# Attention on four row tiles of TensorE, with the next batch's self attention inside the masked one, and slot lists built from one-hots

## The edit

Scores are computed twice. First with queries on partitions ("S"), only for the row maxima, which DVE reduces two heads at a time; then with keys on partitions ("T"), with the negated maximum added by a fourth matmul, so that ACT's exponential leaves the probabilities in the layout that the value product takes. Each of these matmuls contracts 32 rows and is placed on one of four row tiles, one for each head; no stacks are made by DMA. The causal mask is a product with a bf16 identity in S and an affine select by GpSimd in T. The four key blocks of the probabilities are added by DVE, and one product with ones for each head sums over the keys. The order of steps is one list, sorted by a nominal time for each step with a table of fixed shifts (`SHIFT`, 200 or so lines); in it the four self attention units of batch b+1 stand between the second and third masked units of batch b. The batches are unrolled. Wv and Wo share one pair of buffers and are loaded again in each batch from split copies in DRAM. The slot lists are made by DVE comparisons and fp32 matmuls of one-hots, and stay in SBUF. The expert and last phases keep their steps, apart from the table load.

```diff
+def unit_order():
+    order = [(0, 0, g) for g in range(NC_)]
+    for b in range(B):
+        ahead = [(b + 1, 0, g) for g in range(NC_)] if b + 1 < B else []
+        order += [(b, 1, 0), (b, 1, 1)] + ahead + [(b, 1, 2), (b, 1, 3)]
+    return order
...
+Q_BLOCKS = (((3, 0, S),), ((2, 0, S - P), (0, S - P, P)), ((1, 0, 2 * P),))
+K_BLOCKS = (((0, 0, S),), ((1, 0, S - P), (3, S - P, P)), ((2, 0, 2 * P),))
...
+        pair = [ctx.enter_context(nc.psum_tensor(f"pair{i}", [P, 2, 512], F32)) for i in range(PAIRS)]   # PAIRS = 3
+        o_bank = ctx.enter_context(nc.psum_tensor("o_bank", [P, S], F32))
+        misc = ctx.enter_context(nc.psum_tensor("misc", [P, 512], F32))
...
 # TensorE
-                    nc.tensor.matmul(s_bank[n % 4][:, 0:cols], stack["q", buf][:, j, qi * P:(qi + 1) * P],
-                                     stack["k", buf][:, j, 0:cols], start=True, stop=True).then_inc(scored, 1)
-                elif kind == "probsT":
-                    transposed(b, step, [probs[n % PROBS][:, kb * P:(kb + 1) * P] for kb in range(qi + 1)])
+                elif kind == "S":
+                    for qi, at, width in Q_BLOCKS[i]:
+                        for q_half, k_half in (("hi", "hi"), ("hi", "lo"), ("lo", "hi")):
+                            for j in range(HG):
+                                rows = slice(j * DH, (j + 1) * DH)
+                                nc.tensor.matmul(banks[j][:, at:at + width], part["q", q_half, n % 3][rows, qi * P:(qi + 1) * P],
+                                                 part["k", k_half, n % 3][rows, 0:width],
+                                                 start=(at == 0 and q_half == k_half), stop=False,
+                                                 skip_group_check=True, tile_position=(j * DH, 0))
+                    for j in range(HG):
+                        last = nc.tensor.matmul(..., ident_bf[:, :], above, start=False, stop=True, skip_group_check=True)
+                elif kind == "turn":
+                    transposed(bank, [max_cols[:, qi, :] for qi in range(NT)]).then_inc(misc_filled, 1)
+                elif kind == "T":
+                    for kb, at, width in K_BLOCKS[i]:
+                        for p in range(4):
+                            for j in range(HG):
+                                left_op = pick[rows, :] if p == 3 else part["k", ("hi", "hi", "lo")[p], n % 3][rows, cols]
+                                right_op = (maxT[n % 2] if p == 3 else part["q", ("hi", "lo", "hi")[p], n % 3])[rows, S - width:S]
+                                last = nc.tensor.matmul(banks[j][:, at:at + width], left_op, right_op, ...,
+                                                        skip_group_check=True, tile_position=(j * DH, 0))
+                elif kind == "denom":
+                    for j in range(HG):
+                        last = nc.tensor.matmul(bank[j * DH:(j + 1) * DH, :], ones[:, 0:DH], p0[n % 2][:, j, :], ...,
+                                                tile_position=(0, j * DH))
+                elif kind == "slot":
+                    for k in range(CHOICES):
+                        last = nc.tensor.matmul(bank[:, 0:P], rows[:, k, :], cols[:, k, :], ...)
...
 # ScalarE
-                    act.activation(probs[n % PROBS][:, 0:cols], s_bank[n % 4][:, 0:cols], ACT.Exp,
-                                   bias=neg_max[g % 2][:, qi, j:j + 1], scale=-1.0,
-                                   accum_out=denom[g % 2][:, qi, j:j + 1]).then_inc(exped, 1)
+                    for h in range(2):
+                        act.wait_ge(t_filled, n * 6 + i * 2 + h + 1)
+                        act.activation(probs[i][n % 2][:, heads(h), :], pair_of("T", n, i, h)[:, :, 0:width], ACT.Exp,
+                                       scale=SCALE).then_inc(exped, 1)
...
 # VectorE
-                    dve.tensor_tensor_reduce(s, s, mask[:, S - cols:S], -SCALE, first, ALU.add, ALU.min,
-                                             neg_max[g % 2][:, qi, j:j + 1]).then_inc(maxed, 1)
+                        for qi, at, width in Q_BLOCKS[i]:
+                            last = dve.tensor_reduce(neg_max[n % 2][:, qi, heads(h)], pair_of("S", n, i, h)[:, :, at:at + width], AX.X, ALU.max,
+                                                     negate=True)
+                elif kind == "sum":
+                    dst = p0[n % 2][:, :, P:S] if i == 0 else p0[n % 2][:, :, 2 * P:S]
+                    dve.tensor_tensor(dst, dst, p13[n % 2][:, :, 0:S - P] if i == 0 else p2[:, :, :], ALU.add).then_inc(summed_dve, 1)
+                    if i:
+                        dst = p0[n % 2][:, :, S - P:S]
+                        dve.tensor_tensor(dst, dst, p13[n % 2][:, :, S - P:S], ALU.add).then_inc(summed_dve, 1)
...
 # GpSimd
-                pool.wait_ge(slots_free / tokens_stored ...)
-                for t in range(NT):
-                    for j in range(TOPK):
-                        pool.indirect_dma_start(table, ..., ids[:, t:t + 1], None, ...)
+                elif kind == "T":
+                        for at in ((0, S - P) if i == 1 else (0,)):
+                            corner = dst[:, heads(h), at:at + P]
+                            last = pool.affine_select(out=corner, in_=corner, compare_op=ALU.is_ge, fill=0.0, ...)
```

More of the change, by code:

```diff
@@ L45 @@
 BIG = 3.0e38
[L46 to L87, removed]
@@ L90, in batch_steps @@
[L90 to L113, removed]
@@ L116 @@
[L116 to L125, removed]
@@ L128, in copies_first @@
[L128 to L147, removed]
@@ L151 @@
[L151 to L165, removed]
+UNITS = B * 2 * NC_
+WHOLE = 1.5 * 2 ** 23
@@ new lines, with split, unit, slot_start @@
+SLOT_PARTS = 8
+CHOICES = NT * TOPK // SLOT_PARTS
+SLOT = 12.0
+GAP = 24.0
+def unit_order():
[4 more added lines that the diff above has]
+    return order
+ORDER = unit_order()
+UNIT = {u: n for n, u in enumerate(ORDER)}
+def split(n):
+    return ORDER[n]
+def unit(b, a, g):
+    return UNIT[b, a, g]
+def slot_start(n):
+    return n * SLOT + (GAP if n >= NC_ else 0.0)
@@ new lines, in timeline, with put @@
+def timeline():
+    at = []
+    def put(pos, kind, n, i=0):
+        at.append((pos + shift(kind, n, i), len(at), (kind, n, i)))
+    for i, pos in enumerate((-34.0, -33.0, -18.0, -8.5)):
+        put(pos, "w", i)
+    for b in range(B):
+        a0, a3 = slot_start(unit(b, 0, 0)), slot_start(unit(b, 0, NC_ - 1))
+        b0, b3 = slot_start(unit(b, 1, 0)), slot_start(unit(b, 1, NC_ - 1))
+        early = -40.0 if b == 0 else slot_start(unit(b - 1, 1, 0)) - 6.0
+        put(early + 0.5, "load_x", b)
+        put(early + 1.5, "xstat", b)
+        put(early + 4.5, "xnorm", b)
+        for c in range(NC_):
+            put(-32.0 + 3.0 * c if b == 0 else early + 8.0 + 3.0 * c, "xT", b, c)
+        for t in range(NT):
+            put(a0 + (1.6, 5.5, 9.5, 13.5)[t] if b == 0 else a0 - 3.0 + 4.0 * t, "v", b, t)
+        put(a0 + 3.0, "zero", b)
+        put(a0 + 16.0, "load_wo", b)
+        put(-39.0 if b == 0 else a0 + 26.0, "residual", b)
+        gap = a3 + SLOT
+        put(gap + 15.0, "load_ctx", b)
+        for p in range(2):
+            put(gap + 17.6 + 0.4 * p, "projA", b, p)
+            put(gap + 17.8 + 0.4 * p, "projB", b, p)
+        put(gap + 18.4, "norm1", b)
+        put(b0 + 3.5, "blocks", b)
+        for t in range(NT):
+            put(b0 + 6.0 + 2.0 * t, "suffix", b, t)
+        if b + 1 < B:
+            put(gap + 19.5, "load_wv", b + 1)
+        put(b3 + 32.0, "stat2", b)
+        put(b3 + 34.5, "norm2", b)
+        for t in range(NT):
+            put(b3 + 36.5 + 2.5 * t, "x2T", b, t)
+            put(b3 + 37.8 + 2.5 * t, "lg", b, t)
+        put(b3 + 48.8, "logits", b)
+        put(b3 + 52.8, "places", b)
+        for n in range(SLOT_PARTS):
+            put(b3 + 54.0 + (2.5 if b + 1 < B else 0.6) * n, "slot", b, n)
+            if b + 1 < B or n == SLOT_PARTS - 1:
+                put(b3 + 54.05 + (2.5 if b + 1 < B else 0.6) * n, "collect", b, n)
+    put(-8.0, "store_w", 0)
+    put(-7.9, "store_w", 1)
+    for u in range(UNITS):
+        b, a, g = split(u)
+        x = slot_start(u)
+        y = x + SLOT
+        if u == 0:
+            put(-17.0, "k", u)
+            put(-16.0, "q", u)
+        elif a == 1 and g == 0:
+            put(x - 2.0, "k", u)
+            put(x - 1.0, "q", u)
+        else:
+            put(x - 9.0, "k", u)
+            put(x - 5.0, "q", u)
+        for i in range(3):
+            put(x + 4.0 * i, "S", u, i)
+            put(y + 2.0 + 4.0 * i, "T", u, i)
+            put(y + 6.4 + 4.0 * i, "pv", u, i)
+        put(x + 9.4, "max", u)
+        put(x + 10.8, "turn", u)
+        put(y + 10.6, "sum", u, 0)
+        put(y + 15.0, "sum", u, 1)
+        put(y + 14.7, "out", u)
+        put(y + 17.0, "denom", u)
+        if a == 0:
+            put(y + 17.1, "norm", u)
+            put(max(y + 17.5, slot_start(unit(b, 0, NC_ - 1)) + 1.0 + 0.1 * g), "oT", u)
+        else:
+            put(x + 15.0, "tail", u)
```

(154 more changed lines are left out.)

1159 lines of the change are left out of this document (639 added, 520 removed), and 67 rows, old and new, of the table SHIFT.

## The computation

```python
x = _layernorm(x + _L0_attn_ref(x, ...))          # Xn@Wq, Xn@Wk, Xn@Wv, causal softmax, @Wo
x = _layernorm(x + _L0_xattn_ref(x, ctx, ctx))    # softmax(where(causal, qk/sqrt(32), -10000)) v
...
probs = softmax(xf @ router_weight)
topw, topi = top_k(probs, 8)
# the first CAP = 256 tokens of each expert, in order, go through its gate, up and down matrices
x = _layernorm(x + _L0_ffn_ref(x, ...))
```

## Baseline

| | |
|---|---|
| time, median of 3 runs | 1682.48 us (1680.35 to 1693.06) |
| the profiled execution: time, span | 1686.17 us, 1684.6 us |
| PE, weight load, DVE, ACT, POOL busy | 1280.7, 1035.1, 1009.1, 900.6, 702.0 us |
| mean granted TensorE clock | 0.873 |
| PE busy from 1080 to 1660 us (experts), DMA share there | 501.76 us, 0.96 |

### One profiled run, no edit

The page is one execution under the profiler, slowest core; times in us unless marked ns, Lnnn a source line. Parts: engine busy times, 40 slices in busy tenths (PEclk is TensorE's granted clock), DMA queues, the critical chain, the costliest instruction groups (busy, mean ns, idle before and its releaser), DMA issues. The chain is left out here.

```text
span 1684.6 us, 30684 instructions
## 1 busy us (share of the span) xinstructions
PE 1280.7 (76%) x9288; PEld 1035.1 (61%) x9288; DVE 1009.1 (60%) x2404; ACT 900.6 (53%) x2070; POOL 702.0 (42%) x698
## 2 busy tenths in 40 slices
PE   5777787778777787777777761099999999999960
PEld 4565556555456565456665541098888888888850
DVE  4364576364676364675564762077777777777746
ACT  3363563463563463563562650077777777777740
POOL 2010321720321720321721323656767767777644
PEclk9799779798879788899899875599999999999985
DMA  7230413230413230413331211379999999999968
GB/s 228 64 96 16 120 39 103 67 98 11 117 42 106 63 94 16 116 42 109 82 85 32 74 28 53 102 215 273 275 280 281 281 278 277 274 274 284 278 129 299
DMA packets 117306, 240.07 MB, mean 143 GB/s; under 512 B 27152, under 2 KB 33040, under 8 KB 117136
## 3 DMA queue, kind: packets, MB, share of 16 engines
q1 hardware_dynamic: 79568, 156.63, 30.6%
q0 software_dynamic: 37568, 81.36, 20.4%
HBM read 134.95 MB, written 52.63 MB: 111 GB/s over the span
## 5 line engine op out<-in xcount | busy, mean ns | idle before, releaser
L823 ACT ACTIVATE probs<-s_bank,neg_max 128x384 f32<-128x384 f32 (+3 forms) x512 | 268.0, 526 | 173.5 <-DVE neg_max L932 166.7
L640 PE MATMUL ring<-ident,probs 128*128 128x128 f32 x1280 | 272.1, 322 | 113.9 <-ACT probs L823 112.0
L1141 POOL DMA_INDIRECT residual_sum<-y,slots x128 | 240.4, 1878 | 126.6 <-ACT y L1254 107.1
L640 PEld LDWEIGHTS ring<-ident,probs 128*128 128x128 f32 x1280 | 171.4, 159 | 175.3 <-issue 85.2
L691 PE MATMUL s_bank<-stack_k,stack_q 96*128 96x384 f32 (+3 forms) x512 | 227.9, 463 | 27.5 <-DMA stack_q<-part_q_lo 11.3
L1168 PE MATMUL ps_gu<-exT_hi,gu_hi 128*128 128x256 f32 x768 | 223.5, 291 | 0.0
L1168 PE MATMUL ps_gu<-exT_hi,gu_lo 128*128 128x256 f32 x768 | 218.2, 284 | 0.0
L1168 PE MATMUL ps_gu<-exT_lo,gu_hi 128*128 128x256 f32 x768 | 218.1, 284 | 0.0
L1282 DVE TENSOR_TENSOR gu_lo<-gu,gu_hi 128x1536 fp32r<-128x1536 f32 x64 | 112.5, 1758 | 173.8 <-ACT gu_hi L1217 173.8
L932 DVE CUSTOM_DVE_ANT_0 s_bank<-s_bank,mask,least 128x128 f32<-128x128 f32 (+3 forms) x256 | 137.6, 555 | 75.3 <-PE s_bank L691 73.0
L932 DVE CUSTOM_DVE_ANT_0 s_bank<-s_bank,mask 128x128 f32<-128x128 f32 (+3 forms) x256 | 123.8, 503 | 65.4 <-PE s_bank L691 53.4
(11 more groups left out here) (176 smaller groups left out, 2657.3 us busy)
## 6 DMA issues: line engine op xcount, KB each, us to landing
gu<-in_gate_up SPq DMA_DIRECT2D x64, 768.0 KB, 8.3
stack_q<-part_q_hi SPq DMA_DIRECT2D x256, 64.0 KB, 2.4
dn<-in_down SPq DMA_DIRECT2D x64, 256.0 KB, 4.1
stack_k<-part_k_hi SPq DMA_DIRECT2D x192, 64.0 KB
stack_k<-part_k_lo SPq DMA_DIRECT2D x128, 64.0 KB
dn<-in_down SPq DMA_DIRECT2D x64, 128.0 KB, 5.5
stack_q<-part_q_lo POOLq DMA_DIRECT2D x80, 64.0 KB, 2.3
xin<-in_x SPq DMA_DIRECT2D x4, 1024.0 KB, 5.6
```

Of the source, the lines that this page charges most:

```text
L640: last = nc.tensor.transpose(bank[:, P * i:P * (i + 1)], src, ident[:, :])
L823: act.activation(probs[n % PROBS][:, 0:cols], s_bank[n % 4][:, 0:cols], ACT.Exp, bias=neg_max[g % 2][:, qi, j:j + 1], scale=-1.0, accum_ou ...
L1141: pool.indirect_dma_start(acc[e % 2], bass.IndirectOffsetOnAxis(ap=slots[:, e, t:t + 1], axis=0), y[e % 2][:, t, :], None, compute_op=ALU. ...
```

## Forecast, written ahead of the run

TensorE and DVE, both near 180 us a batch, were taken to bound attention, 200 us with gaps against 242. 1682 less 165 us (four batches) and 30 us (routing tail) is 1487; predicted 1485 us, range 1395 to 1590.

## On the chip

The kernel now needs 12.0% less time.

The changed kernel takes 1479.33 us (median of 4 runs, 1476.89 to 1490.71) against 1681.41 us before; the ratio is 0.880, 95% interval 0.874 to 0.887. Its profiled execution has a span of 1479.9 us, 204.7 us less than the 1684.6 us of before, and a mean granted clock of 0.925 against 0.873.

The account below looks back on a forecast made before the run.

Parts of the forecast that it names:

- Row tiles overlap, 7 to 8 us for the two sets of scores of a unit: S and T scores in attention: matmuls on four row tiles overlap, taking 7 to 8 us for a unit's 28 x 1280 columns.
- 16 us over four: S and T of a unit: as many as 70 full matmuls, one by one 0.23 us apart, would take 16 us.
- The column tiles of the kernel before: Sign that row tiles overlap: 350 column-tile matmuls of 304 ns took only 15.1 us busy.
- TensorE 175 to 195 us and DVE some 165 us a batch: Attention: forecast work of each engine a batch; TensorE's is eight units of 16 to 19 us plus some 45 us shared.
- 8 to 11 us: TensorE's unit in attention: masks, turns, values, denominators and making q and k add this, for 16 to 19 us in all.
- DVE's price of 0.70 us for 512 columns: Row maxima in attention: at this price DVE needs 7 us a unit for them.
- 200 us a batch with the gaps, 165 us saved: Attention: both engines near 180 us, with gaps 200 us a batch against 242; four batches save about 165 us.
- removes these transposes: Attention: TensorE's transposes of the probabilities, busy 69 us a batch, go, with their copies and the stacks.
- 30 us from the slot lists in the tail: After the last batch: 32 table transfers (31.5 us) and a round trip give way to about 12 us of one-hots.
- The strongest way to the other side, row tiles that don't overlap, 1780 us: S and T scores: without overlap the kernel ends near 1780 us; chance of slower by over 1% 0.08.
- adds about 9 us to each of 32 units: Cost in attention if the row tiles of S and T don't overlap: about 9 us a unit.
- Both engines near the limit: Attention: TensorE and DVE both near 180 us of work a batch, in an estimated 200 us with gaps.

## Afterwards

### Why the prediction was right, and which steps missed

**The main cause.** The time fell from 1681 to 1479 us because TensorE, the busiest engine in attention, stands idle less (213 us before and 117 us after, in the stretches of 960 and 780 us that hold all but the first 50 us and the routing tail) and runs at a higher granted clock (0.94 against 0.86), by which most of the fall of its busy time from 747 to 663 us came. Two things that the change brought are needed for this, as each was taken away by itself. One is the order in which the steps stand in the engines' lists: with the table of shifts set to zero, which keeps the instructions and changes only their order, the kernel took 1761.8 us, 282 us more, and about 80 us slower than the kernel before. The other is the overlap of the four row tiles: with all four heads on one row tile it took 2243 us, 764 us more, though by an estimate below more than half of that is a lower clock. No run keeps the old transposes in the new order, so what their removal gives by itself isn't shown.

**Row tiles overlap, 7 to 8 us for the two sets of scores of a unit (4 heads of one attention).** The direction was right and the size too high. Four matmuls of 512 columns start 0.23 us after the last four, as one did before. In one stretch of the timeline the three T pieces of a unit take 1.31, 0.68 and 1.15 us, and the S pieces without their masks 0.90, 1.02 and 0.56 us: 5.6 us in all, where 16 us over four would be 4.0 us. So something did stay unhidden, as the prediction said, but less than it took. The column tiles of the kernel before were a fair sign that tiles overlap, but not of how fully.

**TensorE 175 to 195 us and DVE some 165 us a batch.** In two stretches of 197 us from the middle of attention TensorE was busy 178 and 175 us and DVE 162 and 164 us: as forecast, at the lower end. The last 196 us have 141 and 149 us, so the mean of the whole (663 / 4 and 602 / 4) is only 166 and 151 us. The terms of TensorE's unit, 7 to 8 us and 8 to 11 us, add up to 15 to 19 us and not to the 16 to 19 us given, and DVE's 165 us were then called near 180. DVE's price of 0.70 us for 512 columns was a bound from above: a reduce of 1024 took 1.22 us.

**200 us a batch with the gaps, 165 us saved.** A batch took about 195 us (780 / 4), and attention up to the last norm is 178 us shorter. The step "with gaps between them I estimate 200 us" is the one that wasn't earned. It took a gap of some 20 us a batch and named no wait that it comes from. TensorE's idle time was 19 and 22 us in the two middle stretches, 55 us in the last 196 us, and 29 us in the mean; the run without the table has 76 us a batch (305 / 4). The gap belongs to the order of the lists and not to the engines' sums: two kernels with the same instructions stood 282 us apart. That the gap came out near 20 us was luck as far as the prediction goes, and in the last stretch less work than forecast and a larger gap offset each other.

**The clock.** The prediction had no term for it. It priced the new products by rows of 0.23 us for 512 columns, which is full clock, and so counted on a higher clock without saying so; the granted clock was indeed 0.98 from 50 to 650 us, and 0.79 from there to 830 us. Busy time times clock (estimates) is 642 us before and 623 us after, so of the 84 us by which TensorE's busy time fell, some 20 us are work and some 64 us clock. The step "removes these transposes" (69 us a batch) minus what is added comes to next to nothing on TensorE; what went with the transposes is 112 us of waits for the exponentials.

**30 us from the slot lists in the tail.** From the keys of the last batch to the first expert product 34 us were saved, as forecast. But logits now pass through one bank in four turns (22.6 us after the statistics against 14.7 us) and wait behind a slot step of the batch before, so 22.5 us are left, 7.5 us under the forecast. The missing term is what else was moved into that bank. The one-hots of the earlier batches had no price either: TensorE waited 39.6 us for DVE's comparisons, 33.9 us of it in the last 180 us of attention, and one such step held up the start of the last norm by about 3 us. No run took the new slot lists out, so their part rests on the traces alone.

**The strongest way to the other side, row tiles that don't overlap, 1780 us.** Taken away by experiment, the overlap is worth 764 us, and not some 290 us. By an estimate from busy time and granted clock the work grew by 380 us at full clock, about 12 us a unit, so the term "adds about 9 us to each of 32 units" is mis-sized by a third; what it left out is the granted clock, which fell from 0.94 to 0.68 in attention and cost some 430 us more. Another way to a slower kernel, which the prediction didn't name, was the same program in a poorer order, 1762 us. Chances of 0.88 for faster rested on an order that nobody had priced.

**Both engines near the limit.** With two of DVE's three additions of key blocks given to TensorE (80 us less on DVE, 22 us more on TensorE) the kernel took 1475.6 us, the same within the noise: either the chain through the engines set the time, or the two effects cancelled. With the maxima of DVE taken over half of the columns (85 us less work, nothing added elsewhere) it took 1454.2 us, 25 us less. So DVE's work is felt, by about three tenths, but its sum alone doesn't set the time. The Trainium skill, "TensorEngine Tiling (Array Packing)", section "PSUM Bottleneck", says that after a fourfold gain on TensorE the emptying of PSUM may come to limit; the run with halved maxima, which read half as much of PSUM, agrees in part, by these 25 us.

**What stays open.** How much the interleaving of batches gives under the table (without it 10 us, not clear of the noise), what the slot lists and the removal of the transposes give by themselves, and which of the table's shifts carry the 282 us: without the table, halving DVE's reduces gave back only 53 us of them. Why the clock fell so far on one row tile stays open too.

### What to carry to other kernels

Where all engines run in-order lists and share a few PSUM banks, price the order as well as the work: count the gaps of the critical engine in the trace of before, and ask what in the new order closes them. The waits read here suggest, though no run tested it by itself, that a step that frees a bank should stand early in its engine's list, with nothing ahead of it that waits for a third engine, and that the step that takes that bank should have other products ahead of it. A contraction over 32 rows is worth placing on four row tiles: at 512 columns four cost as much as one. Gaps that are closed on TensorE can pay twice, as its clock may rise with them (0.87 with 305 us of gaps, 0.94 with 117 us, the same matmuls). And look at the stretches one by one: a mean gap of 29 us a batch was 19 to 22 us in most of attention and 55 us at its end.

### What the runs showed of the hardware

- Four row tiles overlapped fully at 512 columns: 0.23 us for four against 0.92 us for as many on one tile. At 128 columns four took 0.11 us on four tiles (408.64 to 408.75 us in the changed kernel), and 0.45 us on one tile at full clock (668.53 to 668.98 us), where 384 columns took 0.69 us: on one tile the short ones cost more than their share of columns.
- TensorE's granted clock can be low while it is always busy. With all heads on one row tile it was 0.50 from 500 to 540 us with TensorE busy 39.8 of 40 us, and 1.00 from 660 to 680 us with it busy all the time. In the changed kernel, with the same matmuls on four row tiles, it was 0.97 to 1.00 from 50 to 650 us.
